# A decoder layer on one core: small matmuls of 72 rows or columns, new instruction orders, and matmuls on nothing in six places

**Profiler page.** The page is one execution under the profiler, slowest core; times in us unless marked ns, Lnnn a source line. Parts: engine busy times, 40 slices in busy tenths (PEclk is TensorE's granted clock), DMA queues, the critical chain, the costliest instruction groups (busy, mean ns, idle before and its releaser), DMA issues.

```text
span 351.5 us, 7938 instructions
## 1 busy us (share of the span) xinstructions
PE 313.4 (89%) x2868; PEld 260.9 (74%) x2868; DVE 242.0 (69%) x644; ACT 194.4 (55%) x434; POOL 188.6 (54%) x325
## 2 busy tenths in 40 slices
PE   1489869739888999999999999999999999999994
...
DVE  5359569858966969985694899847797725566232
...
PEclk9999999987998999999999999999999999999999
...
DMA packets 40731, 20.03 MB, mean 57 GB/s; under 512 B 33148, under 2 KB 39004, under 8 KB 40692
## 3 DMA queue, kind: packets, MB, share of 16 engines
...
...
## 4 chain that ended last, share of the span: by engine, by line
PE 72%; DVE 15%; ACT 5%; POOL 4%; issue 3%; DMA 1%; ACTq 0%; POOLq 0%; DVEq 0%
PE bank L1045 31%; PE bank L1264 11%; PE bank L1187 7%; DVE mx L885 4%; PE bank L1129 3%; PE bank L1100 3%; DVE mx L883 3%; ACT prob L640 3%; PE bank L1068 2%; PE bank L1251 2%; PE bank L1164 2%; PE bank L1158 2%; PE bank L1165 1%; PE bank L1199 1%; PE bank L1117 1%
## 5 line engine op out<-in xcount | busy, mean ns | idle before, releaser
L640 ACT ACTIVATE prob<-bank 128x384 f32<-128x384 f32 (+1 forms) x128 | 61.7, 549 | 31.0 <-PE bank L1165 12.1
L747 POOL TENSOR_TENSOR stage<-stage 128x256 f32<-128x256 f32 x44 | 32.3, 737 | 45.5 <-DVE stage L1015 32.0
L741 POOL TENSOR_TENSOR act_l<-stage,act_h 128x256 fp32r<-128x256 f32 (+1 forms) x56 | 41.3, 746 | 27.7 <-ACT act_h L673 27.6
L1010 DVE SCALAR_TENSOR_TENSOR stage<-stage,bank 128x256 f32<-128x256 f32 (+1 forms) x56 | 23.0, 414 | 31.6 <-ACT stage L659 31.0
L673 ACT CAST act_h<-stage 128x256 fp32r<-128x256 f32 (+1 forms) x56 | 22.7, 408 | 38.1 <-PE bank L1264 22.4
L885 DVE TENSOR_REDUCE mx<-bank 128x2 f32<-128x512 f32 x64 | 39.8, 681 | 2.5 <-PE bank L1129 2.5
L659 ACT ACTIVATE stage<-bank 128x256 f32<-128x256 f32 (+1 forms) x56 | 21.6, 386 | 26.5 <-PE bank L1045 16.8
L1264 PE MATMUL bank<-wd_h,act_h 128*128 128x256 f32 (+1 forms) x112 | 34.1, 304 | 1.6 <-POOL act_l L741 1.6
L1045 PE MATMUL bank<-fT_h,wg_h 128*128 128x256 f32 (+1 forms) x112 | 34.4, 307 | 0.6 <-DVE fT_l L816 0.6
L883 DVE TENSOR_REDUCE mx<-bank 128x3 f32<-128x384 f32 x64 | 32.0, 549 | 2.2 <-PE bank L1119 2.0
L1264 PE MATMUL bank<-wd_l,act_h 128*128 128x256 f32 (+1 forms) x112 | 31.6, 282 | 0.0
...
## 6 DMA issues: line engine op xcount, KB each, us to landing
...
```

What stands on the lines that cost most here:

```text
L640: A.activation(prob[:, prob_turn[kind + "_s", b, h], 0:width], banks[kind + "_s", b, h][:, 0:width], ACT.Exp, scale=HD ** -0.5)\
L741: L.tensor_tensor(act_p[1][0:r, m % 2], act[0:r, m % 2], act_p[0][0:r, m % 2], ALU.subtract).then_inc(al_ready.sem, 1)
L747: L.tensor_tensor(act[:, n % 2], act[:, n % 2], cb[:, c // 2 % 2, c % 2 * S:(c % 2 + 1) * S], ALU.mult).then_inc(fc_ready.sem, 1)
L1010: V.scalar_tensor_tensor(part, part, 1.0, g, ALU.add, ALU.mult).then_inc(fa_ready.sem, 1)
```

**Old kernel.**

| what | value |
|---|---|
| time, median of 3 runs | 355.44 us (354.49 to 355.71) |
| profiled execution: time, span | 353.3 us, 351.5 us |
| mean granted TensorE clock | 0.983 |
| TensorE matmuls | 313.4 us busy, 2868 instructions |
| VectorE, ScalarE, GpSimd busy | 242.0, 194.4, 188.6 us |
| chain that ended last | TensorE 72%, VectorE 15%, ScalarE 5%, GpSimd 4% |

**Task.**

```python
def reference(x, ctx, ...):                       # layernorm has no weights
    x = x + self_attention(layernorm(x))          # 16 heads of 16, 4 kv heads, rope, causal, out projection, rms norm
    x = x + cross_attention(layernorm(x), ctx)    # 16 heads, rms norm of q and k, keys are all 256 context tokens
    x = x + ffn(layernorm(x))
    return x

def ffn(h):                                       # 8 experts of 176, top 2, and a shared one of 352
    scores = softmax(h @ gate_weight.T); topk_w, topk_idx = top_k(scores, 2)
    combine = zeros((T, 8)).at[arange(T)[:, None], topk_idx].add(topk_w)
    gu = einsum('th,efh->tef', h, gate_up_weights)
    y = einsum('tef,te,ehf->th', silu(gu[..., :176]) * gu[..., 176:], combine, down_weights)
    return y + (silu(sg) * su) @ shared_down.T    # sg, su = halves of h @ shared_gate_up.T
```

**Modification.** The contraction of `cb`, and the columns of `nm` and `cpt`, go from 24 to 72, the added ones zero; `gl` uses all 104 rows of the last chunk. TensorE gets a step `warm` in six places: matmuls of 512 columns into `Y`, of zeros (the first three) or of the bf16 identity, whose result nobody reads. All orders and the bank list are new. `mask_k` goes; its matmul now uses `mask_q` as weights and the identity as data. Some copies of the values' result (`self_v`, `x_v`) move from VectorE to ScalarE. The first tanh of each batch waits for the copy of the logits, and the router's scratch `gt` moves into `stage`.

```diff
+WIDE = 72
 PLAN = {"tensor": """
-        ln0_T.0 qkv0.0 qkv1.0 self_T0.0 self_T1.0 self_Tk.0 ...
-        ... self_nm0.1 qkv0.2 self_m12.1 self_m13.1 qkv1.2 self_m14.1 self_m15.1 self_s0.1 ...
-        ... self_s14.1 self_s15.1 self_v2.1 x_T0.0 x_T1.0 x_m0.0 ...
-        ... x_m14.0 self_proj.1 x_m15.0 x_s0.0 ...
-        ... gl.3 F1.3 D13.2 F2.3 F3.3 D0.3 D1.3 cpt.3 cb0.3 cb1.3 F4.3 F5.3 F6.3 F7.3 D2.3 D3.3 cb2.3 ...
+        warm0.0 ln0_T.0 warm1.0 qkv0.0 qkv1.0 warm2.0 self_T0.0 self_Tk.0 ...
+        ... self_proj.0 ctx_k.1 self_nm0.1 warm3.0 self_s0.1 ...
+        ... self_Tk.2 self_v2.1 warm4.0 x_T0.0 x_T1.0 self_v3.1 x_m0.0 ...
+        ... x_m15.0 warm5.0 x_s0.0 ...
+        ... gl.3 F1.3 D12.2 D13.2 F2.3 D0.3 F3.3 D1.3 cpt.3 D2.3 cb0.3 cb1.3 cb2.3 cb3.3 cb4.3 cb5.3 F4.3 ...
+WARM = (12, 8, 23, 12, 15, 8,)
+WARM_FIRST = 3
-        sel_exp = sb("sel_exp", [3 * E, NEC, P], BF16)
+        sel_exp = sb("sel_exp", [WIDE, NEC, P], BF16)
-        mp = sb("mp", [P, 2, TT, 3, NH // 2], BF16)
+        mp_wide = sb("mp", [P, 2, TT, WIDE], BF16)
+        mp = mp_wide[:, :, :, 0:3 * NH // 2].rearrange("p a t (r h) -> p a t r h", r=3)
-        cpT = stage[0:3 * E, 0, 2 * S:2 * S + P].bitcast(BF16)
+        cpT = stage[0:WIDE, 0, 2 * S:2 * S + P].bitcast(BF16)
-        gt = sb("gt", [P, 6, TT, E])
+        gt = stage[:, 0, 2 * S + P:2 * S + P + 6 * TT * E].rearrange("p (k t e) -> p k t e", t=TT, e=E)
+            for wide in (sel_exp, mp_wide, cp_wide):
+                L.memset(wide[:].bitcast(F32), 0.0).then_inc(wide_zero, 1)
+            V.memset(prob[:, 0], 0.0).then_inc(warm_ready, 1)
 def gate_tanh(b, n):
-                e.wait_ge(*banks.ready("F", b, n))
+                if n == 0:
+                    e.wait_ge(*lgT_ready(b, 1))
+                else:
+                    e.wait_ge(*banks.ready("F", b, n))
 def maxima(kind):
-                    ps = banks[st, b, half][0:3 * NH // 2, 0:S]
+                    ps = banks[st, b, half][0:WIDE, 0:S]
-                        ins = e.matmul(ps[:, tile(t)], mp[:, half, t].rearrange("p r h -> p (r h)"), identb[:], ...
+                        ins = e.matmul(ps[:, tile(t)], mp_wide[:, half, t], identb[:], ...
 def scores(kind):
-                        e.matmul(diagonal(ps), identb[:], mask_k[:].unsqueeze(1).to_broadcast([P, 2, P]),
+                        e.matmul(diagonal(ps), mask_q[:], identb[:].unsqueeze(1).to_broadcast([P, 2, P]),
 def logits(b):
-                    ins = e.matmul(banks["gl", b, 0][:, t * E:(t + 1) * E], lgT[FLAST:FLAST + E, tile(t)],
-                                   ident[FLAST:FLAST + E, FLAST:FLAST + E], ...
+                    ins = e.matmul(banks["gl", b, 0][:, t * E:(t + 1) * E], lgT[0:FLAST + E, tile(t)],
+                                   ident[0:FLAST + E, FLAST:FLAST + E], ...
 def router_out(b):
-                    ins = e.transpose(banks["cpt", b, 0][0:3 * E, 0:P].bitcast(BF16)[:, tile(t)],
-                                      cp[:, t].rearrange("p r e -> p (r e)"), identb[:])
+                    ins = e.transpose(banks["cpt", b, 0][0:WIDE, 0:P].bitcast(BF16)[:, tile(t)], cp_wide[:, t], identb[:])
+            def warm(b, n):
+                if n == 0:
+                    e.wait_ge(warm_ready, 1)
+                nothing = prob[:, 0].bitcast(BF16)
+                lhs, rhs = (nothing[:, 0:P], nothing[:, 0:2 * S]) if n < WARM_FIRST else (identb[:], identb[:].unsqueeze(1).to_broadcast([P, 4, P]))
+                for _ in range(WARM[n]):
+                    e.matmul(Y[:], lhs, rhs, start=True, stop=True, skip_group_check=True)
```

More of the change, by code:

```diff
@@ L59 @@
[L59 to L70, removed]
@@ L146 @@
[L146 to L149 removed]
+        warm0.0 ln0_T.0 warm1.0 qkv0.0 qkv1.0 warm2.0 self_T0.0 self_Tk.0 self_T1.0 self_T2.0 self_T3.0 self_m0.0 self_m1.0 self_m2.0 self_m3.0
@@ new lines @@
+        self_m4.0 ln0_T.1 self_m5.0 self_m6.0 self_m7.0 self_m8.0 self_m9.0 self_m10.0 self_m11.0 ctx_k.0 self_m12.0 self_nm0.0 self_m13.0 self_m14.0
+        qkv0.1 self_m15.0 qkv1.1 ctx_v.0 self_s0.0 self_nm1.0 self_s1.0 self_s2.0 self_s3.0 self_s4.0 self_s5.0 self_s6.0 self_s7.0 self_v0.0
+        self_s8.0 self_s9.0 self_s10.0 self_s11.0 self_s12.0 self_s13.0 self_v1.0 self_s14.0 self_T0.1 self_s15.0 self_Tk.1 self_v2.0 self_T1.1
+        self_m0.1 self_m1.1 self_m2.1 self_m3.1 self_v3.0 self_m4.1 self_m5.1 self_m6.1 self_m7.1 ln0_T.2 self_m8.1 self_o0.0 self_o1.0 self_m9.1
@@ new lines @@
+        self_m10.1 self_m11.1 self_y.0 qkv0.2 qkv1.2 self_m12.1 self_m13.1 self_m14.1 self_m15.1 self_proj.0 ctx_k.1 self_nm0.1 warm3.0 self_s0.1
+        self_s1.1 self_s2.1 self_nm1.1 self_s3.1 self_s4.1 self_s5.1 self_s6.1 self_s7.1 ln1_T.0 self_v0.1 self_s8.1 self_s9.1 xq.0 self_s10.1
+        self_v1.1 self_s11.1 self_s12.1 self_s13.1 self_s14.1 self_s15.1 self_Tk.2 self_v2.1 warm4.0 x_T0.0 x_T1.0 self_v3.1 x_m0.0 x_m1.0 x_m2.0
+        x_m3.0 x_m4.0 x_m5.0 x_m6.0 self_o0.1 self_o1.1 x_m7.0 x_m8.0 x_m9.0 x_m10.0 x_m11.0 x_m12.0 x_nm0.0 x_m13.0 x_m14.0 x_m15.0 warm5.0 x_s0.0
@@ new lines @@
+        x_s1.0 x_s2.0 x_s3.0 self_T0.2 self_y.1 x_s4.0 x_s5.0 x_s6.0 x_s7.0 x_v0.0 x_nm1.0 self_proj.1 self_T1.2 x_v1.0 self_m0.2 x_s8.0 x_s9.0
+        x_s10.0 x_s11.0 x_s12.0 x_s13.0 x_s14.0 x_s15.0 self_m1.2 x_v2.0 self_m2.2 self_m3.2 self_m4.2 self_m5.2 self_m6.2 self_m7.2 x_v3.0 self_m8.2
+        self_m9.2 ctx_v.1 self_nm0.2 x_o0.0 x_o1.0 ln0_T.3 self_m10.2 self_m11.2 self_m12.2 self_m13.2 x_y.0 ctx_k.2 qkv0.3 qkv1.3 self_m14.2
+        self_m15.2 self_s0.2 self_s1.2 self_s2.2 self_s3.2 x_proj.0 self_s4.2 ln1_T.1 self_s5.2 self_nm1.2 self_s6.2 self_v0.2 self_s7.2 xq.1
@@ new lines @@
+        self_v1.2 self_s8.2 self_s9.2 self_s10.2 self_s11.2 ln2_T.0 self_s12.2 self_s13.2 self_s14.2 self_s15.2 self_Tk.3 self_v2.2 F0.0 F1.0 x_T0.1
+        x_T1.1 F2.0 x_m0.1 x_m1.1 x_m2.1 x_m3.1 x_m4.1 gl.0 D0.0 D1.0 x_m5.1 x_m6.1 F3.0 x_m7.1 x_m8.1 x_m9.1 x_m10.1 self_v3.2 x_m11.1 x_m12.1
+        x_nm0.1 self_o0.2 D2.0 x_m13.1 self_o1.2 x_m14.1 x_m15.1 x_s0.1 x_s1.1 x_s2.1 x_s3.1 self_T0.3 x_s4.1 x_s5.1 x_nm1.1 self_y.2 x_v0.1 self_m0.3
+        self_m1.3 self_m2.3 self_m3.3 x_s6.1 x_s7.1 self_T1.3 x_s8.1 x_s9.1 x_s10.1 x_s11.1 x_v1.1 x_s12.1 self_m4.3 self_proj.2 cpt.0 x_s13.1 x_s14.1
@@ new lines @@
+        x_s15.1 x_v2.1 cb0.0 F4.0 self_m5.3 self_m6.3 self_m7.3 x_v3.1 ctx_v.2 D3.0 self_nm0.3 self_m8.3 self_m9.3 self_m10.3 self_m11.3 x_o0.1 x_o1.1
+        self_m12.3 self_m13.3 self_m14.3 ctx_k.3 x_y.1 self_m15.3 self_s0.3 D4.0 self_s1.3 self_s2.3 self_s3.3 self_s4.3 self_s5.3 self_s6.3 self_s7.3
+        self_nm1.3 x_proj.1 self_v0.3 F5.0 ln1_T.2 self_s8.3 self_v1.3 self_s9.3 self_s10.3 self_s11.3 self_s12.3 self_s13.3 xq.2 self_v2.3 self_s14.3
+        self_s15.3 cb1.0 F6.0 F7.0 cb2.0 cb3.0 cb4.0 cb5.0 self_v3.3 D5.0 self_o0.3 self_o1.3 D6.0 F8.0 x_T0.2 x_T1.2 D7.0 F9.0 x_m0.2 F10.0 D8.0
@@ new lines @@
+        x_m1.2 x_m2.2 F11.0 x_m3.2 F12.0 x_m4.2 F13.0 x_m5.2 ln2_T.1 D9.0 D10.0 x_m6.2 x_m7.2 x_m8.2 x_m9.2 self_y.3 F0.1 x_m10.2 x_m11.2 x_m12.2
+        x_nm0.2 D11.0 gl.1 D12.0 F1.1 x_m13.2 x_m14.2 x_s0.2 D13.0 x_m15.2 self_proj.3 x_s1.2 x_s2.2 x_s3.2 x_s4.2 D0.1 D1.1 x_nm1.2 x_s5.2 x_s6.2
+        x_v0.2 x_s7.2 F2.1 F3.1 x_v1.2 cpt.1 x_s8.2 x_s9.2 x_s10.2 ln1_T.3 x_s11.2 cb0.1 F4.1 F5.1 xq.3 x_v2.2 x_s12.2 x_s13.2 x_s14.2 x_s15.2 D2.1
+        D3.1 cb1.1 F6.1 x_v3.2 ctx_v.3 x_o0.2 x_o1.2 F7.1 x_y.2 D4.1 cb2.1 cb3.1 F8.1 cb4.1 x_proj.2 x_T0.3 x_T1.3 F9.1 x_m0.3 x_m1.3 x_m2.3 x_m3.3
@@ new lines @@
+        x_m4.3 F10.1 x_m5.3 x_m6.3 x_m7.3 F11.1 x_m8.3 x_m9.3 F12.1 x_m10.3 x_m11.3 x_nm0.3 D5.1 D6.1 x_m12.3 F13.1 x_m13.3 ln2_T.2 cb5.1 D7.1 D8.1
+        x_s0.3 x_s1.3 F0.2 x_s2.3 x_m14.3 D9.1 D10.1 x_m15.3 x_s3.3 x_s4.3 gl.2 F1.2 x_s5.3 x_v0.3 x_s6.3 x_nm1.3 D11.1 x_s7.3 F2.2 x_v1.3 D12.1
+        x_s8.3 x_s9.3 x_s10.3 x_s11.3 D13.1 x_s12.3 x_s13.3 x_s14.3 cpt.2 F3.2 x_s15.3 x_v2.3 D0.2 D1.2 cb0.2 cb1.2 cb2.2 x_v3.3 cb3.2 D2.2 x_o0.3
+        x_o1.3 cb4.2 D3.2 cb5.2 F4.2 x_y.3 F5.2 F6.2 x_proj.3 D4.2 F7.2 D5.2 F8.2 D6.2 F9.2 F10.2 F11.2 D7.2 F12.2 F13.2 ln2_T.3 D8.2 D9.2 F0.3 D10.2
@@ new lines @@
+        D11.2 gl.3 F1.3 D12.2 D13.2 F2.3 D0.3 F3.3 D1.3 cpt.3 D2.3 cb0.3 cb1.3 cb2.3 cb3.3 cb4.3 cb5.3 F4.3 F5.3 D3.3 F6.3 F7.3 D4.3 F8.3 D5.3 D6.3
+        F9.3 D7.3 F10.3 F11.3 D8.3 F12.3 D9.3 F13.3 D10.3 D11.3 D12.3 D13.3""",
+    "vector": """
+        ln0s.0 ln0n.0 ln0_T.0 qkv0.0 qkv1.0 const.0 ln0s.1 self_T0.0 self_Tk.0 self_T2.0 ln0n.1 self_m0.0 self_m1.0 self_m2.0 self_m3.0 self_m4.0
+        self_m5.0 self_m6.0 self_m7.0 ln0_T.1 self_m8.0 self_m9.0 self_m10.0 self_m11.0 self_nm0.0 self_m12.0 self_m13.0 self_m14.0 self_m15.0 ctx_k.0
+        qkv0.1 qkv1.1 self_nm1.0 ctx_v.0 ln0s.2 self_v0.0 ck_norm.0 self_v1.0 self_T0.1 self_Tk.1 self_v2.0 self_m0.1 self_m1.1 self_m2.1 self_m3.1
+        ln0n.2 ln0s.3 self_v3.0 self_m4.1 self_m5.1 self_m6.1 self_d0.0 self_d1.0 self_o0.0 self_o1.0 ln0_T.2 self_m7.1 self_m8.1 self_m9.1 self_m10.1
```

(78 more changed lines are left out.)

133 lines of the change are left out of this document (24 added, 109 removed).

**Forecast.** TensorE was taken to bound the kernel, busy for 313.4 of 351.5 us; savings of 3 + 2 + 2.5 + 1 = 8.5 us gave 347.0 us, range 340.0 to 353.5, with faster at 0.84.

**After the run.** Change in run time: -4.6%.

| what | before | after |
|---|---|---|
| time, median of 6 runs | 355.57 us (354.49 to 356.94) | 339.11 us (338.21 to 341.05) |
| ratio, 95% interval | | 0.9539 (0.9507 to 0.9571) |
| span of the profiled execution | 351.5 us | 336.6 us |
| mean granted TensorE clock in it | 0.983 | 0.995 |

What follows compares the result with a forecast made beforehand.

Steps and rivals of the forecast that it cites:

- First three fillers: At the start, 2.4 GHz saves 1.9 us on twelve projections, 0.9 on sixteen transposes; with first transposes some 3 us.
- Last three fillers: After two later waits with granted clock 0.50, keeping 2.4 GHz saves at least 1.5 us, taken as 2.
- Widening: 24-row pairs take 0.32 us against 0.24 for 96-row; 48 groups at 0.08 us, at most 3.8 us, taken as 2.5.
- the discount: On the small matmuls' 3.8 us: several groups end in a wait, so only 2.5 us was taken.
- Orders: First fp32 matmul behind bf16 is longer; an order with fewer changes saves about 1 us.
- The other side: Waits shorter than fillers: 13 of 19 us filler work on TensorE's path, against 8.5 gained, giving 360 us; slower 0.08.

**Why the prediction was wrong.**

The time fell from 355.6 to 339.1 us, and the main cause is two things of nearly equal size on TensorE: small matmuls that no longer use a 24-row, 24-column or 8-row form (6.7 us), and six steps of matmuls on nothing, the fillers, that hold its clock at 2.4 GHz for nearly the whole span (7.2 us). The new orders and the small edits that came with them are the rest (2.5 us). Taking each part away from the changed kernel, or adding it to the kernel with the new orders alone, gives the same sum: 355.8 us before, 353.3 with the new orders alone, 346.3 with the widening too, 343.2 with the first three fillers, 339.1 with all six.

The prediction named the clock and the small matmuls, and both hold; but it forecast a gain of 8.5 us, to 347.0 us and 340.0 at the lowest, and 339.11 us came out. The widening was priced 4.2 us too low, the last three fillers 2.1 and the orders 1.5. Point by point:

- **First three fillers, forecast 3 us: right in the sum.** Taken alone they brought 3.0 us in the new order and 4.0 us in the old one. That the sum fits so well is partly luck: the first matmul for the maxima came 3.0 us sooner, and of this the stretch up to the first transposes of the query and key parts gave 1.5 us (17.49 instead of 19.00), where 1.9 had been counted for the projections, and the forty transposes 1.5 (2.35 instead of 3.86), where 0.9 had been counted for sixteen of them. The step read the early clock from the pace of the matmuls (384 columns in 0.32 us) and not from the printed 1.00, and that was the sound reading: after the change the same matmuls come every 0.17 to 0.18 us, and the first record of full clock moves from 22.37 to 5.51 us. The Trainium skill, "TensorE: Matmul & The Clock Gate", Part 1, says that the throttled clock is the default and activity releases it; the trace agrees, with matmuls at the 1.2 GHz pace after an idle start.
- **Last three fillers, forecast 2 us: 4.1 us measured.** The step priced the slow stretches of the old order by the busy time in two of their windows (0.95 and 2.00 us). The trace of the kernel before has 10.2 us at 0.50 there; the changed kernel without fillers has 17.1 us, in three stretches, two of them begun in waits of 3.7 and 2.9 us and the third behind matmuls that kept waiting for VectorE's maxima. Not all of that need be the order: the profiled execution of the kernel before had a mean clock of 0.983, and 18 of the 20 executions timed beside the experiments had 0.966 to 0.975, so they spent more time at 0.50. One trace was too little to price this term. Little was lost behind the fillers: compared matmul by matmul, the profiled execution with all six led that with the first three by 4.9 us at 95 us and by 4.8 at the end. What VectorE's maxima took of the gain ahead of that, no run separated.
- **Widening, "worth 3.8 us at most", taken as 2.5: 6.7 us measured, and 5.5 us in the old order. This step failed most.** It took 48 groups at 0.08 us, the excess between a small pair's start and the next group's start, less a third for waits. But a visit to a small form costs on both sides. At the one place that the prediction looked at, widening alone in the old order took 0.29 us away (1.74 against 1.45 us for the same thirteen matmuls). In the new order, where TensorE visits the small forms 37 times (74 passages in or out; the old order has 87), the changed kernel and the one with narrow small matmuls can be compared matmul by matmul: the 26 visits behind 150 us became shorter by 0.23 us on average, 6.0 us in all. So the price failed and not the discount: the 11 visits ahead of 150 us became shorter by 1.9 us, and of that TensorE's lead kept 0.5 (1.0 us at 20 us, 1.5 at 150). The Trainium skill, "TensorEngine Tiling (Array Packing)", Key Properties, says that changing the tiling mode drains TensorE; the trace fits that, with the weight loads idle for 0.21 us on either side of a 24-row pair and no gap beside one of 72 rows, though no record names the mode.
- **Orders, forecast 1 us for fewer changes between bf16 and fp32: 2.5 us measured, and hardly for that reason.** The longer first fp32 matmul behind bf16, which the step took for that cost, seems to be no loss, only a start recorded early. With the widening alone in the old order the bf16 pair ahead took 0.14 us and the first fp32 matmul 0.21, together the 0.35 us of three matmuls at full pace. Nor did such changes become fewer where no small group takes part (158 before, 162 in the new orders alone); with the small groups counted they did (206 and 190), and what those gave was not measured. What in the new orders gave the 2.5 us, waits that overlap better or the copies moved to ScalarE, no run separated.
- **The other side, 360 us by fillers longer than their waits: did not come.** The fillers are 21.0 us of busy time, and in their places TensorE's waits went away or shrank: from 5.36 to 0.42 us before the first transposes, from 3.7 to 1.1 before self scores, from 2.9 to none before the transposes of the cross queries. Only the last filler, 3.08 us and most of it at 0.50, clearly outlasts its wait: from the start of the last matmuls ahead of it to the first cross scores it is 4.13 us with it and 2.99 without any filler (87.95 - 83.82, 94.05 - 91.06). A shorter one was not tried.

Where the gains are kept shows when the same matmuls of two profiled executions are compared by their starts, one execution of each kernel. The changed kernel leads the one without fillers by 3.6 us from 20 to 60 us, by 8.9 at 105 us, and by 8.5 from 120 us to the end: later waits took almost nothing back. Against the kernel with narrow small matmuls it leads by 1.5 us at 150 us and by 7.1 at the end, so the widening pays where TensorE hardly waits (all its gaps behind 150 us are 1.8 us). In the old order the widened kernel is 2.8 us behind the kernel before at 150 us, after a later start and more stretches at 0.50, and 2.7 ahead at the end; that its measured gain is 5.5 us and not 6.7 may come from there. What remains open is why the waits ahead of 120 us did not take back the fillers' lead, and what in the new orders gave the 2.5 us.
